# Linear attention: who weights and adds the two results of the first experts

### What is the reference?

```python
t = t + _L2_ffn_ref(_ln_t(t), ...)        # out = y[e0] * w[e0] + y[e1] * w[e1], two experts per token
t = t + _L3_attn_ref(_ln_t(t), L3_attn_Wq, L3_attn_Wkv)
t = t + _L3_ffn_ref(_ln_t(t), ...)

def _L3_attn_ref(x, Wq, Wkv):
    q = (x @ Wq.T).reshape(B, N, h, d)
    kv = (x @ Wkv.T).reshape(B, N, 2, h, d)
    Q, K = elu(q) + 1.0, elu(kv[:, :, 0]) + 1.0
    v = kv[:, :, 1] / N
    KV = einsum('nshd,nshv->nhdv', K, v)
    Z = 1.0 / (einsum('nlhd,nhd->nlh', Q, K.sum(axis=1)) + EPS)
    return einsum('nlhd,nhdv,nlh->nlhv', Q, KV, Z) * N
```

### Which lines change?

Pool takes the second choice: when an image's results have landed it multiplies the second choice by its weight in place (one instruction per tile), and then adds both tiles to the tokens in one instruction. VectorE waits for that and then weights and adds the first choice, two instructions per image in place of four.

```diff
@@ linear_attention
-        first_added, combined, stats_ready, var_ready, log_ready, rstd_ready, shift_ready = (
+        second_scaled, second_added, combined, stats_ready, var_ready, log_ready, rstd_ready, shift_ready = (
@@ gpsimd, after the mask
+            for n in range(N):
+                pool.wait_ge(gathered[n % 4], 16 * (n // 4 + 1))
+                for t in range(2):
+                    tile = 2 * n + t
+                    y = yg[:, n % 4, t, 1, :]
+                    ins = nc.gpsimd.tensor_scalar(y, y, first.weight[:, 1, tile:tile + 1], None, ALU.mult)
+                ins.then_inc(second_scaled, 1)
+                pool.wait_ge(second_scaled, n + 1)
+                t = T[:, 2 * n:2 * n + 2, :]
+                nc.gpsimd.tensor_tensor(t, t, yg[:, n % 4, :, 1, :], ALU.add).then_inc(second_added, 1)
@@ vector, combine_first
-                dve.wait_ge(gathered[at.b4], 16 * (at.round + 1))
-                for c in range(2):
-                    if c == 1:
-                        dve.wait_ge(first_added, at.n + 1)
-                    for t in range(2):
-                        tile = 2 * at.n + t
-                        ins = nc.vector.scalar_tensor_tensor(
-                            tokens(tile), yg[:, at.b4, t, c, :], first.weight[:, c, bass.ds(tile, 1)], tokens(tile),
-                            ALU.mult, ALU.add)
-                    ins.then_inc((first_added, combined)[c], 1)
+                dve.wait_ge(second_added, at.n + 1)
+                for t in range(2):
+                    tile = 2 * at.n + t
+                    ins = nc.vector.scalar_tensor_tensor(
+                        tokens(tile), yg[:, at.b4, t, 0, :], first.weight[:, 0, bass.ds(tile, 1)], tokens(tile),
+                        ALU.mult, ALU.add)
+                ins.then_inc(combined, 1)
```

More of the change, by code:

```diff
@@ L1396, in linear_attention @@
         gathered = [k.sem(f"e_gathered{b}") for b in range(4)]
-        first_added, combined, stats_ready, var_ready, log_ready, rstd_ready, shift_ready = (
-            k.sem(f"e_{s}") for s in ("first_added", "combined", "stats_rd", "var_rd", "log_rd", "rstd_rd", "shift_rd"))
+        second_scaled, second_added, combined, stats_ready, var_ready, log_ready, rstd_ready, shift_ready = (
+            k.sem(f"e_{s}") for s in ("second_scaled", "second_added", "combined", "stats_rd", "var_rd", "log_rd", "rstd_rd", "shift_rd"))
         xn_ready, xT_ps, xT_ready, q_ps, kv_ps, q_parts, kv_parts, qf_ready, kf_ready = (
```

### What does the profiler show before the change?

How to read it: one execution, slowest core, us unless ns; L and a number is a source line. 1 busy time by engine, 2 the same in 40 slices (tenths; PEclk the granted TensorE clock), 3 DMA queues, 4 the chain that set the end, 5 groups by cost and what they waited for, 6 DMA issues and landing times. The chain is left out here.

```text
span 778.9 us, 17718 instructions
## 1 busy us (share of the span) xinstructions
PE 688.1 (88%) x5041; PEld 520.1 (67%) x5041; DVE 544.3 (70%) x1778; ACT 416.4 (53%) x1114; POOL 395.1 (51%) x457
## 2 busy tenths in 40 slices
PE   2797988888898888899999567889899999999996
PEld 1454765666666654588888256766588888888871
DVE  7754875899999995688887579979454544445534
ACT  2241435788888873366665287832344444444435
POOL 4600334467888885266666200020566676766740
PEclk9999999999999999999999799988999999999999
DMA  6200100011111112444443322115111111111209
GB/s 214 72 1 5 25 1 1 14 43 43 53 49 53 51 49 84 114 125 127 130 126 101 118 74 78 34 42 111 35 45 46 47 49 42 49 48 45 49 20 323
DMA packets 52745, 53.29 MB, mean 68 GB/s; under 512 B 13475, under 2 KB 41515, under 8 KB 52400
## 3 DMA queue, kind: packets, MB, share of 16 engines
q1 hardware_dynamic: 43216, 34.45, 15.9%
q0 software_dynamic: 8864, 17.46, 7.7%
q10 hardware_dynamic: 576, 0.27, 0.1%
HBM read 30.40 MB, written 18.47 MB: 63 GB/s over the span
## 5 line engine op out<-in xcount | busy, mean ns | idle before, releaser
L2395 DVE TENSOR_TENSOR f_h<-ps,f_silu 128x512 f32<-128x512 f32 x71 | 49.1, 691 | 94.6 <-ACT f_silu L2345 94.4
L2345 ACT ACTIVATE f_silu<-ps 128x512 f32<-128x512 f32 x71 | 42.4, 597 | 109.6 <-PE ps L2284 109.6
L2234 POOL DMA_INDIRECT f_results<-f_y,f_scatter x71 | 71.8, 1011 | 47.1 <-issue 33.0
L2234 POOL DMA_INDIRECT d_results<-d_y,d_xg x71 | 69.4, 978 | 47.5 <-DVE d_y L2401 25.4
L1300 POOL DMA_INDIRECT f_xg<-f_token_rows,f_gather x71 | 69.0, 972 | 43.0 <-issue 19.2
L1174 DVE TENSOR_REDUCE negmax<-ps 128x2 f32<-128x512 f32 x128 | 82.3, 686 | 9.3 <-PE ps L988 7.8
L881 ACT ACTIVATE X<-ps 128x512 f32<-128x512 f32 x128 | 69.7, 601 | 25.7 <-PE ps L1007 25.7
L2305 PE MATMUL ps<-f_w_out,f_hT 128*128 x568 | 75.2, 275 | 0.6 <-DVE f_y L2401 0.6
L1833 POOL DMA_INDIRECT d_rows<-d_row_buffers,d_slot x64 | 62.7, 979 | 24.4 <-issue 14.6
L2305 PEld LDWEIGHTS ps<-f_w_out,f_hT 128*128 128x128 f32 x568 | 69.1, 192 | 0.8 <-issue 0.8
L2284 PE MATMUL ps<-f_w_high,f_x_high 128*128 x142 | 50.5, 437 | 0.0
(11 more groups left out here) (367 smaller groups left out, 1929.2 us busy)
## 6 DMA issues: line engine op xcount, KB each, us to landing
d_xg<-d_rows SPq DMA_DIRECT2D x71, 66.0 KB
d_row_buffers<-T SPq DMA_DIRECT2D x32, 128.0 KB, 2.3
f_raw<-in_f_in SPq DMA_DIRECT2D x16, 256.0 KB
e_yg<-d_results SPq DMA_DIRECT2D x16, 256.0 KB, 2.7
f_ys<-f_results SPq DMA_DIRECT2D x8, 512.0 KB, 6.5
X<-in_x SPq DMA_DIRECT2D x4, 512.0 KB, 5.4
d_raw<-in_d_in SPq DMA_DIRECT2D x8, 256.0 KB, 2.8
f_token_rows<-T SPq DMA_DIRECT2D x16, 128.0 KB, 2.3
```

Source lines behind the costliest of these rows:

```text
L2234: nc.gpsimd.indirect_dma_start(moe.y_dram, bass.IndirectOffsetOnAxis(ap=at, axis=0), y[:, n % RING, :], None, bounds_check=TOK * moe.TOP - ...
L2345: nc.scalar.activation(silu[:, n % 2, :], GATE(n), ACT.Silu).then_inc(silu_ready, 1)
L2395: nc.vector.tensor_tensor(h[:, n % 2, :], UP(n), silu[:, n % 2, :], ALU.mult).then_inc(h_ready, 1)
```

### How long did it take before?

| | |
|---|---|
| time, median of 3 runs | 786.04 us (784.72 to 788.7) |
| the profiled execution, its own time | 780.64 us |
| its span | 778.9 us |
| busy, of the whole span: PE, DVE, ACT, POOL | 688.1, 544.3, 416.4, 395.1 us |
| granted TensorE clock, mean of the span | 0.975 of full speed |
| the stage in question | about 436 to 517 us |

### Faster or slower?

New time over old: 0.9965, so close to no change.

With the change the kernel takes 779.41 us (median of 17 runs, 775.25 to 782.85); the kernel before, run beside it, takes 782.1 us (17 runs, 779.44 to 788.7; its first three are those of the table ahead). The ratio is 0.9965, 95% interval 0.9949 to 0.9982: faster, by about 2.7 us, and within half a per cent.

What follows compares the result with a forecast made beforehand. VectorE was taken to pace the linear attention, with a floor of about 3.5 us per step from the other engines. A steady gain of 4.2 us less a 1.5 us later fill gave about -2.8 us: 783.2 us, range 780.0 to 787.0.

Steps and rivals of the forecast that it cites:

- A saving of 0.6 us per paced step: Linear attention, 465 to 499 us: step falls from 4.38 to 3.8 us; about eight steps gain 4.9 us, less 0.5 to 1.
- The reason I gave for the loss: Steady steps of the linear attention: 0.5 to 1 us of the gain given back, since ScalarE and TensorE come close to binding.
- A fill that comes 1.5 us later: Start of the linear attention: Pool must scale and add first, 1.9 to 2.1 us per image, so the first shift comes later.
- The strongest way to slower: SBUF hindrance: Pool instructions take twice as long, fill loses 4 to 5 us, VectorE's stretch a tenth; slower by over 0.5%: 0.11.
- The predicted time of 783.2 us: Whole kernel: about -2.8 us from -4.2 + 1.5; range 780.0 to 787.0 us, within 0.5% given 0.60.

### Why was the prediction right in its sum and wrong in its time?

**The main cause.** The kernel is 0.35% faster (2.7 us of 782.1) because VectorE, which sets the pace of the steady part of the linear attention, lost two of its four combine instructions per image: nine steps fell from 38.2 to 34.0 us in the traces. With two instructions of the same shape given back to VectorE and all else as in the change, the same nine steps took 39.6 us and the kernel 0.8% more than before (ratio 1.0082, 1.0048 to 1.0116). About 1.5 us of the gain is paid back in the fill, where Pool's work stands ahead of VectorE's.

**A saving of 0.6 us per paced step, 4.2 us in all after some loss: right.** The trace shows 4.2 us (38.2 - 34.0). The sum is loose by 0.1 us in two places (8 x 0.6 is 4.8, and -4.2 + 1.5 is -2.7), which changes nothing. With the second choice left out, so that VectorE has its two instructions and Pool no work, the nine steps take 33.3 us, so 4.9 us is what the shorter list is worth. Up to 0.12 us per step of it belongs to the wait between the choices that went with the instructions, which I had not counted apart: four instructions without that wait made a step of 4.26 us, with it 4.38.

**The reason I gave for the loss, ScalarE and TensorE coming close to binding: wrong.** With the second choice left out the step is 3.75 us with VectorE at 9.76 us of 10, so the others do not bind there. The 0.7 us lost (34.0 against 33.3) go to Pool holding VectorE up: over the nine steps the k feature, the shift and the other instructions with two operands in SBUF ran 0.6 us longer than at their means in the kernel before. In the run with images 0 to 3 on VectorE alone the nine steps lost 0.1 us only (33.4), so the loss depends on how the two happen to meet. That the 0.5 to 1 us given back fits the 0.7 us is luck.

**A fill that comes 1.5 us later by Pool's 1.9 to 2.1 us per image: right.** The first shift, which the normalised tokens wait for, started 8.4 us after the first load before (444.1 - 435.7) and 9.9 us with the change (446.72 - 436.8), the first feature 1.5 us later too. Pool took 1.24 us for the two scalings and 0.72 for the add. The loads did not come later: the first engine to use the results of images 0 and 1 started 2.7 and 5.3 us after the first load in both kernels (VectorE at 438.32 and 440.96, Pool at 439.48 and 442.04). With the first four images combined on VectorE alone, and the clock held at 1.00 in both by more warm-up products on TensorE, the first feature came after 13.2 us, with Pool after 15.1, in one trace each.

**What the sum left out.** The three steps after the first feature went from 12.3 to 11.8 us, a gain of 0.4 that had no term: the stage gained 3.1 us in the traces and not 2.7. These steps move with the granted clock of TensorE: where it stood at 0.50 into them they took 12.3 us (the kernel before, which also has the longer list, for 0.7 us of them), 13.8 (images 0 to 3 on VectorE alone, for 6.8 us) and 14.0 (Pool busy beside the kernel before, for 7 us); where it was at 1.00 through them, 11.3 to 11.8. I had no term for the clock there.

**The strongest way to slower, both engines hindering each other on SBUF, 790 us: real, but mis-sized for the change.** Pool's add took 793 ns on the mean (723 in another stage of the kernel before), the scaling 672 (609). Where VectorE kept its four instructions and Pool worked beside it on buffers that nobody else reads, the kernel lost 6 us (ratio 1.0077, 1.005 to 1.0105), 3.1 of them in the nine steps; in the change, 0.7.

**The predicted time of 783.2 us, range 780 to 787: the step that failed is the level it was reckoned from.** I took 2.8 us from the median of three runs, 786.04 us. Over 17 runs the kernel before has a median of 782.1, and its profiled execution, shown beside the three, had taken 780.64. The measured difference is 2.7 us; from 782.1 the same sum would have been 779.3, and 779.41 was measured. All three runs lay above the profiled one, by 4 to 8 us, which is more than the whole change is worth, and the low end of the range should have allowed for it.

### What carries over to other kernels?

Where one engine is full through a steady part, an idle engine can take instructions from it at nearly their full worth, as long as it can run ahead; what it adds stands unhidden in the fill, once, so count the fill apart. Look at which of the first engine's instructions read two operands from SBUF, since these are the ones that waited for Pool here, and at what Pool is given: its add held VectorE up by as much as 0.57 us at a time, its scaling by no more than 0.15. Before a difference of a few microseconds is put on a level, ask how far single runs of that kernel lie apart.

### What did the runs show of the hardware?

A short instruction of VectorE can wait until a Pool instruction ends. With the change the k feature, 0.42 us before, ran beside Pool's add like this:

```profile
459.82 0.98 POOL L1466 TENSOR_TENSOR T<-T,e_yg 128x256 f32<-128x256 f32 x1
...
460.22 0.86 DVE L1631 SCALAR_TENSOR_TENSOR e_k<-e_k_exp,e_k_pos 128x256 f32<-128x256 f32 x1
```

and with Pool busy beside the kernel before, the shift went from 0.15 to 0.69 us and ended with Pool's add. Only VectorE's instructions with two operands in SBUF were stretched (the combine, the shift, the features, seldom the new tokens' add); the normalised heads (285 to 286 ns) and the masked sums (292 to 295), which read PSUM, and the moments (280 to 282) were not, in any of the runs with Pool at work. Pool's add and its scaling differ: in these six traces VectorE's instructions were held up by more than 0.15 us 34 times, each time beside an add, and by 0.15 us at most beside a scaling alone. Where VectorE started inside a scaling it was mostly the scaling that became longer: with Pool busy beside the kernel before, two scalings took 1.44 us (1.18 undisturbed) and the four combines beside them 1.25 us, as without Pool. The Trainium skill, page "SBUF — State Buffer", section "SBUF: two separate sides", states that a VectorE instruction with two SBUF inputs and a GpSimd instruction that reads SBUF share an exclusive lock, and that whoever comes second fully blocks. The traces agree for the add, with the 0.54 us by which the shift was held up, and not for the scaling. Why the two differ is not shown. Pool loses as well: its scaling took 591 to 932 ns in the change, its add 721 to 982.

TensorE's clock in the fill did not follow from the idle time just before it alone. In the kernel before, TensorE had been idle for 2.9 us, and the clock was at 0.50 from 446.7 to 450.1 us and at 1.00 after it; with images 0 to 3 on VectorE alone it had been idle for 2.9 us too, then 1.2 us more before the second pair of transposes (0.65 us before), and the clock was at 0.50 from 446.9 to 457.2 us, which made three steps 13.8 us, against 11.3 at 1.00. Three to five more warm-up products on operands already there kept it at 1.00 through the fill. It could still fall later: with three more products and images 0 to 3 on VectorE alone it was at 0.50 from 472.7 to 476.1 us, after TensorE had been idle for 2.0 us.
